# Mixture-of-experts tiles of two independent groups of 128 rows

### What is the reference?

```python
x = x + _L0_conv_ref(_ln_c(x), L0_conv_W_weight)
t = _to_tokens(x)
t = t + _L0_ffn_ref(_ln_t(t), Wr, W1, W2)
...
# inside _L0_ffn_ref: D, F, E, TOP_K = 128, 512, 8, 2
probs = softmax(xf @ Wr)
w, idx = top_k(probs, TOP_K)
for expert, (w1, w2, g) in enumerate(...):
    h = gelu(xf @ w1)
    acc = acc + g[:, None] * (h @ w2)
```

### What was edited?

Each of the two groups of 128 rows of a tile now has its own expert and its own place in DRAM. The filled regions are cut into groups of 128, so at most 53 tiles of two groups are needed in place of 56. A tile is loaded in two transfers. Since the groups can differ in expert, `up` runs its matmuls for each group of 128 columns, and `down` takes the weights by group. The registers for the experts' offsets are loaded twice in a pass. The loop runs 6 passes, and the last 5 tiles are written out, without turns and first layers of tiles beyond the last.

```diff
-MT, SUB = 256, 2
-REGION = TOK + MT
-SLOT_TILES = 2 * TOK // MT + E - 1
+ST, SUB = 128, 2
+MT = ST * SUB
+REGION = TOK + ST
+SLOT_TILES = -(-(2 * TOK // ST + E - 1) // SUB)
 UN = 8
-ITERS = SLOT_TILES // UN
+ITERS, LEFT = divmod(SLOT_TILES, UN)
 AHEAD = 3
-NTAB = SLOT_TILES + AHEAD
+NTAB = SLOT_TILES * SUB
...
             def load(m, r, it):
-                r0 = sp.value_load(table[0:1, ds(NTAB + m, 1)], min_val=0, max_val=SLOTS - MT)
+                r0 = [sp.value_load(table[0:1, ds(m * SUB + (NTAB + u), 1)], min_val=0, max_val=SLOTS - ST) for u in range(SUB)]
                 sp.wait_ge(s_ysc[r], it * (SUB * 16) + 16)
-                sp.dma_start(xg[r], slot_dram[ds(r0, MT), :].rearrange("(s p) w -> p s w", s=SUB)).then_inc(s_xg[r], 16)
+                for u in range(SUB):
+                    sp.dma_start(xg[r][:, u, :], slot_dram[ds(r0[u], ST), :]).then_inc(s_xg[r], 16)
...
             def up(i, r, w):
                 pe.wait_ge(s_xTc, i + 1)
-                for c in range(FC):
-                    hi = w1hi[:, ds(w + c * C, C)]
-                    lo = w1lo[:, ds(w + c * C, C)]
-                    dst = ps_h[r % 2][:, c // 2, (c % 2) * MT:(c % 2 + 1) * MT]
-                    xhi, xlo = xT[r % 4][:, 0:MT], xT[r % 4][:, MT:2 * MT]
-                    nc.tensor.matmul(dst, hi, xhi, start=True, stop=False)
-                    nc.tensor.matmul(dst, hi, xlo, start=False, stop=False)
-                    ins = nc.tensor.matmul(dst, lo, xhi, start=False, stop=True)
+                for u in range(SUB):
+                    xhi, xlo = [xT[r % 4][:, h * MT + u * ST:h * MT + (u + 1) * ST] for h in range(2)]
+                    for c in range(FC):
+                        hi = w1hi[:, ds(w[u] + c * C, C)]
+                        lo = w1lo[:, ds(w[u] + c * C, C)]
+                        dst = ps_h[r % 2][:, c // 2, (c % 2) * MT + u * ST:(c % 2) * MT + (u + 1) * ST]
+                        nc.tensor.matmul(dst, hi, xhi, start=True, stop=False)
+                        nc.tensor.matmul(dst, hi, xlo, start=False, stop=False)
+                        ins = nc.tensor.matmul(dst, lo, xhi, start=False, stop=True)
                 ins.then_inc(s_F1, 1)
 
             def down(i, r, w):
                 pe.wait_ge(s_split, i + 1)
                 pe.wait_ge(s_ye, i + 1)
-                hi = [w2hi[:, ds(w + c * C, C)] for c in range(FC)]
-                lo = [w2lo[:, ds(w + c * C, C)] for c in range(FC)]
                 for u in range(SUB):
+                    hi = [w2hi[:, ds(w[u] + c * C, C)] for c in range(FC)]
+                    lo = [w2lo[:, ds(w[u] + c * C, C)] for c in range(FC)]
...
+            def tiles(it, r0, count, ahead=UN):
+
+                w = experts((it * UN + r0) * SUB, min(count + AHEAD - 1, ahead) * SUB)
+                for k in range(count):
+                    r = r0 + k
+                    i = it * UN + r
+                    if k + AHEAD < ahead:
+                        pe.wait_ge(s_xTc, i + 2)
+                        turn(i + AHEAD, r + AHEAD, it)
+                    if k + 2 < ahead:
+                        pe.wait_ge(s_gelu, i + 1)
+                        up(i + 2, r + 2, w[(k + 2) * SUB:(k + 3) * SUB])
+                    down(i, r, w[k * SUB:(k + 1) * SUB])
+
             with pe.Fori(0, ITERS) as it:
-                w = experts(it * UN, UN + AHEAD - 1)
-                for r in range(UN):
-                    i = it * UN + r
-                    pe.wait_ge(s_xTc, i + 2)
-                    turn(i + AHEAD, r + AHEAD, it)
-                    pe.wait_ge(s_gelu, i + 1)
-                    up(i + 2, r + 2, w[r + 2])
-                    down(i, r, w[r])
+                tiles(it, 0, UN // 2)
+                tiles(it, UN // 2, UN // 2)
+            tiles(ITERS, 0, LEFT, LEFT)
```

More of the change, by code:

```diff
@@ L29 @@
 ROW = C + 2
-MT, SUB = 256, 2
-REGION = TOK + MT
-SLOT_TILES = 2 * TOK // MT + E - 1
+ST, SUB = 128, 2
+MT = ST * SUB
+REGION = TOK + ST
+SLOT_TILES = -(-(2 * TOK // ST + E - 1) // SUB)
 UN = 8
-ITERS = SLOT_TILES // UN
+ITERS, LEFT = divmod(SLOT_TILES, UN)
 AHEAD = 3
-NTAB = SLOT_TILES + AHEAD
+NTAB = SLOT_TILES * SUB
 HALVES, JH = 2 * CLIPS, J2 // 2
-NTHR = -(-TOK // MT)
-SLOTS = E * REGION + MT
+NTHR = -(-TOK // ST)
+SLOTS = E * REGION + ST
 NOWHERE = 1 << 20
@@ L45 @@
 EARLY = 2 * UN
+NLATE = NTAB - EARLY * SUB
 FIRST = 2 * CT * (CLIPS - 2)
-assert SLOT_TILES % UN == 0
-assert FIRST - E * (MT - 1) > MT * (EARLY - 1)
+assert FIRST - E * (ST - 1) > ST * (EARLY * SUB - 1)
+assert EARLY % UN == 0 and LEFT >= AHEAD
 UNITS = []
@@ L74, in constants @@
         e * REGION,
-        MT * np.arange(NTHR),
+        ST * np.arange(NTHR),
         (e[None, :] <= e[:, None]).ravel(),
@@ L191, in metaformer @@
         skip = sb("skip", [P2, E])
-        past = free[0:1, E * NTHR:E * NTHR + NTAB * E].rearrange("p (i e) -> p i e", e=E)
-        pastd = free[0:1, E * NTHR + NTAB * E:E * NTHR + 2 * NTAB * E].rearrange("p (i e) -> p i e", e=E)
+        past = free[0:1, E * NTHR:E * NTHR + NLATE * E].rearrange("p (i e) -> p i e", e=E)
+        pastd = free[0:1, E * NTHR + NLATE * E:E * NTHR + 2 * NLATE * E].rearrange("p (i e) -> p i e", e=E)
         tabf = sb("tabf", [1, 2, NTAB])
         table = sb("table", [1, 2 * NTAB + E], I32)
-        pad = sb("pad", [C, SUB, ROW])
+        pad = sb("pad", [C, ROW])
         def cells(room, at, n, count):
@@ L302, in _ @@
             for e in range(E):
-                r0 = sp.value_load(table[0:1, 2 * NTAB + e:2 * NTAB + e + 1], min_val=0, max_val=E * REGION - MT)
-                sp.dma_start(slot_dram[ds(r0, MT), :].rearrange("(s p) w -> p s w", s=SUB), pad[:]).then_inc(s_padw, 16)
+                r0 = sp.value_load(table[0:1, 2 * NTAB + e:2 * NTAB + e + 1], min_val=0, max_val=E * REGION - ST)
+                sp.dma_start(slot_dram[ds(r0, ST), :], pad[:]).then_inc(s_padw, 16)
             with sp.Fori(1, EARLY // UN) as it:
@@ L316, in _ @@
                     load(it * UN + r, r, it)
-            for r in range(AHEAD):
-                load(SLOT_TILES + r, r, ITERS)
+            for r in range(LEFT):
+                load(ITERS * UN + r, r, ITERS)
             for r in range(UN):
-                sp.wait_ge(s_ysc[r], 16 + SUB * 16 * ITERS)
-            sp.wait_ge(s_F1, SLOT_TILES + AHEAD - 1)
+                sp.wait_ge(s_ysc[r], 16 + SUB * 16 * (ITERS + (r < LEFT)))
+            sp.wait_ge(s_F1, SLOT_TILES)
             sp.wait_ge(s_F2, SLOT_TILES + 2)
@@ L343, in _ @@
             pool.wait_ge(s_pad, 1)
-            nc.gpsimd.memset(pad[:].bitcast(U32)[:, :, C:C + 1], NOWHERE).then_inc(s_pad, 1)
+            nc.gpsimd.memset(pad[:].bitcast(U32)[:, C:C + 1], NOWHERE).then_inc(s_pad, 1)
             pool.wait_ge(s_pad, 2)
-            share = -(-MT // (2 + UN))
+            share = -(-ST // (2 + UN))
             for i, s in enumerate(s_sc + s_ysc):
-                n = min(share, MT - i * share)
-                nc.gpsimd.dma_start(slot_dram[ds(E * REGION + i * share, n), :], pad[0:n, 0, :]).then_inc(s, 16)
+                n = min(share, ST - i * share)
+                nc.gpsimd.dma_start(slot_dram[ds(E * REGION + i * share, n), :], pad[0:n, :]).then_inc(s, 16)
             for k, (wf, hi, lo) in enumerate(((w1f, w1hi, w1lo), (w2f, w2hi, w2lo))):
@@ L403, in _ @@
                     combine(it * UN + r, r)
+            for r in range(LEFT):
+                combine(ITERS * UN + r, r)
         @block.scalar
@@ L522, in _, with tile @@
                 gelu(i, i)
+            def tile(it, r, more=True):
+                i = it * UN + r
+                if more:
+                    act.wait_ge(s_split, i + 1)
+                    gelu(i + 2, r % 2)
+                act.wait_ge(s_F2, i + 3)
+                act.wait_ge(s_ysc[r], it * (SUB * 16) + 16)
+                for u in range(SUB):
+                    ins = nc.scalar.activation(ysb[r][:, u, :], ps_y[r % 2][u], ACT.Copy,
+                                               scale=xg[r][:, u, C + 1:C + 2])
+                ins.then_inc(s_ye, 1)
             with act.Fori(0, ITERS) as it:
                 for r in range(UN):
-                    i = it * UN + r
[L526 to L533, removed]
+                    tile(it, r)
+            for r in range(LEFT):
+                tile(ITERS, r, r + 2 < LEFT)
         @block.tensor
@@ L659, in turn @@
             def turn(i, r, it):
-                pe.wait_ge(s_xg[r % UN], (it + r // UN) * 16 + 16)
+                pe.wait_ge(s_xg[r % UN], (it + r // UN) * (SUB * 16) + SUB * 16)
                 pe.sem_inc(s_tgo, 1)
@@ L696, in _ @@
             pe.wait_ge(s_idx, CLIPS + CREDIT)
-            first = experts(0, AHEAD - 1)
+            first = experts(0, (AHEAD - 1) * SUB)
             for i in range(AHEAD):
@@ L702, in _ @@
                 if i:
-                    up(i - 1, i - 1, first[i - 1])
+                    up(i - 1, i - 1, first[(i - 1) * SUB:i * SUB])
             pe.wait_ge(s_tab, 5)
-            with pe.Fori(0, ITERS) as it:
```

(48 more changed lines are left out.)

### Where does the old version spend its time?

The page is one execution under the profiler, slowest core; times in us unless marked ns, Lnnn a source line. Parts: engine busy times, 40 slices in busy tenths (PEclk is TensorE's granted clock), DMA queues, the critical chain, the costliest instruction groups (busy, mean ns, idle before and its releaser), DMA issues.

```text
span 484.6 us, 9415 instructions
## 1 busy us (share of the span) xinstructions
PE 323.6 (67%) x2925; PEld 265.0 (55%) x2926; DVE 323.8 (67%) x617; ACT 188.5 (39%) x353; POOL 271.0 (56%) x245
## 2 busy tenths in 40 slices
PE   2737944588589833614840576899999999994252
PEld 1633634247437710513830455789898989894242
DVE  0383598688868899877750323678777778783373
ACT  1202933541743452435420221556565656563000
POOL 5000291000677578777777777777777777776000
PEclk9999999665655665556885977999999999999555
DMA  8900000200311111141412222333333323230999
GB/s 225 305 0 2 0 0 1 68 0 0 102 43 39 32 43 34 44 117 55 129 44 60 68 58 63 93 88 94 92 87 87 85 79 87 77 87 7 240 290 259
DMA packets 50317, 39.76 MB, mean 82 GB/s; under 512 B 6431, under 2 KB 44877, under 8 KB 50299
## 3 DMA queue, kind: packets, MB, share of 16 engines
q1 hardware_dynamic: 39840, 21.85, 18.2%
q0 software_dynamic: 7488, 13.10, 8.9%
q10 hardware_dynamic: 2971, 4.60, 3.2%
HBM read 22.17 MB, written 18.27 MB: 83 GB/s over the span
## 4 chain that ended last, share of the span: by engine, by line
PE 36%; POOL 21%; DVE 15%; issue 13%; DMA 7%; SPq 4%; ACT 2%; POOLq 1%; DVEq 0%; ACTq 0%
POOL slot_rows L357 17%; DVE acc L837 4%; POOL expert_rows L385 4%; PE ps L551 4%; PE ps L675 4%; PE ps L676 4%; PE ps L677 4%; SPq L328 4%; PE ps L690 4%; PE ps L689 4%; PE ps L691 4%; DMA big<-in_L_ffn_W 3%; PE ps L586 3%; PE ps L664 2%; PE ps L565 2%
## 5 line engine op out<-in xcount | busy, mean ns | idle before, releaser
L357 POOL DMA_INDIRECT slot_rows<-rows,idx x112 | 123.5, 1103 | 85.7 <-DVE idx L921 52.2
L518 ACT ACTIVATE xc<-ps,zscale 128x1024 f32<-128x1024 f32 x58 | 64.6, 1114 | 104.6 <-PE ps L677 104.6
L689 PE MATMUL ps<-w2hi,xc 128*128 x448 | 79.1, 221 | 0.0
L690 PE MATMUL ps<-w2lo,xc 128*128 x448 | 78.9, 220 | 0.0
L691 PE MATMUL ps<-w2hi,xs 128*128 x448 | 78.8, 220 | 0.0
L1019 DVE TENSOR_SCALAR xc<-xc,hscale 128x1024 f16<-128x1024 f32 x57 | 43.1, 757 | 51.7 <-PE ps L691 51.7
L1021 DVE SCALAR_TENSOR_TENSOR xs<-xc,hscale 128x1024 f16<-128x1024 f32 x57 | 73.2, 1284 | 2.0
L385 POOL DMA_INDIRECT expert_rows<-xs,acc x56 | 63.4, 1132 | 19.2 <-issue 16.5
L675 PE MATMUL ps<-xs,w1hi 128*128 128x256 f16 x232 | 67.4, 291 | 0.2 <-DVE xs L1015 0.2
L676 PE MATMUL ps<-xs,w1hi 128*128 128x256 f16 x232 | 67.3, 290 | 0.0
L677 PE MATMUL ps<-xs,w1lo 128*128 128x256 f16 x232 | 67.2, 290 | 0.0
(11 more groups left out here) (155 smaller groups left out, 651.6 us busy)
## 6 DMA issues: line engine op xcount, KB each, us to landing
acc<-slot_rows SPq DMA_DIRECT2D x45, 130.0 KB, 2.2
xs<-in_x SPq DMA_DIRECT2D x4, 784.0 KB, 5.2
big<-expert_rows SPq DMA_DIRECT2D x8, 392.0 KB, 7.9
out<-x_all SPq DMA_DIRECT2D x8, 392.0 KB, 6.9
big<-in_L_ffn_W ACTq DMA_DIRECT2D x1, 2048.0 KB, 8.6
prod<-slot_rows SPq DMA_DIRECT2D x14, 130.0 KB
slot_rows<-rows,idx POOLq DMA_INDIRECT x112, 2.3
slot_rows<-pad SPq DMA_DIRECT2D x8, 130.0 KB
```

The source lines that it names most:

```text
L357: nc.gpsimd.indirect_dma_start(slot_dram, bass.IndirectOffsetOnAxis(idx[b][:, j, q:q + 1], 0), rows[b][:, j, q, :], None).then_inc(s_sc[b] ...
L518: nc.scalar.activation(hf[k].rearrange("p (u f) -> p u f", u=2), ps_h[k], ACT.Gelu, scale=zscale[:, 0:1]).then_inc(s_gelu, 1)
L689: nc.tensor.matmul(dst, hh, hi[c], start=(c == 0), stop=False)
L690: nc.tensor.matmul(dst, hh, lo[c], start=False, stop=False)
```

### How fast was the old version?

| | us |
|---|---|
| time, median of 3 (lowest to highest) | 488.09 (487.94 to 489.11) |
| the profiled execution's own time | 486.44 |
| its span | 484.6 |
| PE busy | 323.6 |
| DVE busy | 323.8 |
| ACT busy | 188.5 |
| POOL busy | 271.0 |
| POOL, scatters of token rows, x112 | 123.5 |

### Did it help?

Slower: a run takes 11.0% more time than it did.

The changed kernel takes 542.04 us (median of 4 runs, 537.16 to 543.16); the kernel before 488.01 us beside it (485.51 to 489.11). The ratio is 1.110, with a 95% interval of 1.102 to 1.118: 54 us slower. Every ratio here is taken over the runs in the chip's faster state alone, so it can differ a little from the ratio of the two medians beside it.

What follows compares the result with a forecast made beforehand. TensorE was taken to bound the expert stage from about 306 us; 11.9 us removed, against 2 us for the first layer and 4 to 5 for pauses, gave 5.5 less: 488.1 - 5.5 = 482.6, predicted 483 us, range 478 to 491.

Steps and rivals of the forecast that it cites:

- What bounds the stage: Expert stage: TensorE holds it from about 306 to 442 us; before that tiles wait for GpSimd's scatters, left unchanged.
- What is saved: After 306 us: three tiles (8.6 us) and three turns and two first layers in the written-out end (3.3): 11.9 us.
- First layer in 24 matmuls of 128 columns: TensorE's first layer: 24 x 0.056 against 1.29 us, adding 0.05 us a tile, 2 us over 42 tiles.
- Second load of offsets in a pass: Mid-pass loading: 0.7 to 0.8 us for each of five new pauses, 0.1 more on old ones, 4 to 5 us.
- every 20 ns instead of 28: TensorE's sequencer: the spacing at which instructions come after the change, with twice as many weight addresses from registers.
- the strongest way to slower: TensorE's sequencer can't keep up: a tile takes 0.3 us more instead of 0.05, adding 10.5 us, about 493 us.
- the end, from TensorE's last matmul on: After the expert stage: loads, sums and stores were to stay unchanged.

### Why was the prediction wrong?

The measured 542.0 us lies far above the predicted 483 us (478 to 491), and on the other side of the kernel before. The main cause is TensorE's sequencer. Each weight address taken from a register costs an instruction that the sequencer works off by itself, about 0.12 us; a tile has 33 of them after the change and had 17 before, and two waits for semaphores beside them. 35 x 0.119 = 4.2 us is above the 2.9 us that the array needs for a tile, 19 x 0.119 = 2.3 us is below it. That is 1.25 to 1.28 us more in each of some 42 tiles. Two runs show it from both sides: with all weight addresses fixed, the changed kernel took 479.1 us at 2.90 us a tile; with 33 register instructions a tile, and of the rest only the first layer in 128 columns, the kernel before took 547.5 us at 4.15 us a tile. That first layer by itself left it at 2.90 us a tile.

- **What bounds the stage.** Foretold: TensorE from 306 us on, GpSimd until then, whose scatters hold the tiles back. This held, but in the changed kernel it is TensorE's sequencer and not its array; the turn at which the hold ends stands at 306.26 us before and 305.66 us after.
- **What is saved.** Foretold: 11.9 us for three tiles and for the turns and first layers of tiles that don't exist. No run took this part alone. The whole of the stage behind 306 us fits it: 42 x 1.28 = 53.8 us for the register instructions, less 11.9, plus 2.0 us more of pauses in each of about five passes (36.44 - 8 x 4.15 = 3.2 us, against 24.15 - 8 x 2.87 = 1.2) make 52 us; the stage grew by 51.5.
- **First layer in 24 matmuls of 128 columns.** Foretold: 0.05 us a tile. Held: the kernel before with this alone had tiles of 2.90 us in place of 2.87, and the ratio of the times was 1.003 (0.997 to 1.009). The Trainium skill, "TensorE: Matmul & The Clock Gate", section "Wait — 56ns, not 53.3ns?", says that matmuls and weight loads go to the engine without the sequencer's microcode, and that a warm 128-column matmul takes 55.6 ns from start to start; the trace agrees with 0.056 us through whole tiles.
- **Second load of offsets in a pass.** Foretold: 0.7 to 0.8 us, so with 0.1 us on the old load and 0.4 for the columns some 1.2 to 1.3 us more a pass. With the first layer's addresses fixed a pass took 25.5 us in place of 24.15, 1.4 more. In the changed kernel itself the loads show as 0.90 and 1.58 us: matmuls start 0.09 us behind their register instructions there, so none are queued to hide a load behind (0.53 us before). Behind the pause of 1.57 us ahead of the turn at 402.32 us the granted clock fell to 1.2 GHz for about 3 us, and the next turn came 5.0 us later; but the one behind it came after 3.71, and the two tiles together took 8.71 us where two at full clock took 8.69 (420.22 to 428.91). The low clock cost nothing there, since the array wasn't the bound.
- **The step that failed.** The prediction averaged over all instructions ("every 20 ns instead of 28") and allowed a tile 0.05 us more, for the columns alone, with 0.3 us, 493 us in all, as the strongest way to slower. The mechanism named there was the right one, and its size was 1.28 us a tile. A matmul is nearly free to the sequencer and a register instruction costs about 0.12 us, so the mean over both says nothing. The Trainium skill, "Advanced Engine Details and Errata", section "Sequencer Loop", says that an engine's instruction is pushed into a queue, while the sequencer executes a control instruction itself. The trace agrees, with register arithmetic as a control instruction: its starts lie 0.112 to 0.124 us apart with one matmul or two between them. The cost adds up: where each matmul of the kernel before's second layer was given an address of its own, three took 0.36 us in the median.
- **Could it have been seen before?** Yes. The trace of the kernel before records its register instructions too, 0.112 us apart behind a simple one and 0.124 us behind a fused one. 16 more a tile at 0.12 us on top of 19 x 0.119 = 2.3 us make 4.2 us, far above 2.9. The rows of the matmuls don't show it, since these ran 0.056 us apart right behind one another: a second-layer matmul started 0.53 us behind its register instruction (median), so the sequencer had a reserve. The bunching was in the program: 8 of the 17 register instructions stood in the first half of the second layer, and its matmuls ran at full pace off the queue that the 1.3 us of the 256-column first layer had let fill. That pace was taken as one that could be kept up.
- **Without this cause** the forecast would probably still have been too good. With the first layer's addresses fixed, which leaves the old 17 register instructions a tile, the kernel took 488.7 us in one run, not 483; the kernel before itself varied from 480.7 to 489.3 us, so the gap isn't certain. In the two traces GpSimd's hold lets go at 307.95 us in place of 306.26 (over all eight traces it lies between 301.57 and 307.95, so this needn't be the change), the stage behind it is 3.2 us shorter (131.8 in place of 135.0) and not 5.5, and the end, from TensorE's last matmul on, is 3.7 us longer (47.0 in place of 43.3; more of it below). The last two were missed.

### What carries over to other kernels?

Count the register instructions in TensorE's program apart from the matmuls, one for each distinct register-addressed operand, with the semaphore waits, at about 0.12 us each as here, and compare the sum of a loop body with the array's time for it. Below it (19 of them, 2.3 us against 2.87) they were free; above it (27 and 35) they were the bound, and almost no idle time was charged to TensorE inside a tile, only starts that stand further apart. The starts of the sequencer's own instructions give the price from the trace of the kernel before. Cutting a tile in two with an address each doubles them even where the arithmetic stays the same, so an experiment with fixed addresses is a quick test of what such a change can bring at best.

### What did the runs show beside it?

A queue of matmuls builds up while the array runs at the lower clock. First busy times and granted clock of a stretch of the kernel after: the stretch, its length, busy us of PE, PEld, DVE, ACT and POOL with their counts, granted clock, DMA share, GB/s. Then TensorE's timeline shortly behind it.

```profile
403.60:406.60 3.00, 3.00 (x31) 3.00 (x30) 0.00 (x0) 1.11 (x1) 1.10 (x2) 0.50 0.25 72
```

```profile
408.39 0.22 PE L688 MATMUL ps<-xs,w1hi 128*128 128x128 f16 x1
408.44 0.22 PE L689 MATMUL ps<-xs,w1hi 128*128 128x128 f16 x1
408.50 0.22 PE L690 MATMUL ps<-xs,w1lo 128*128 128x128 f16 x1
408.61 0.23 PE L688 MATMUL ps<-xs,w1hi 128*128 128x128 f16 x1
...
408.95 0.23 PE L702 MATMUL ps<-w2hi,xc 128*128 x1
409.06 0.22 PE L703 MATMUL ps<-w2lo,xc 128*128 x1
```

At 0.50 of the full clock a matmul takes 0.107 us and the sequencer gets ahead: the second-layer matmuls of L703 start 0.09 us behind their register instructions before it, and 0.71 us at 406.67. When the clock is back at 2.4 GHz the first layer runs 0.056 us apart up to 408.50 us, and from there each new address shows. A stretch at full pace is thus no proof that the sequencer keeps up.

The end of the kernel, from the start of the last scatter on, is 42.9 us in the changed kernel (539.4 - 496.50, one trace of each kernel) and 40.2 us before (484.6 - 444.44). It goes with the 53-tile version, not with its speed: 42.7 us with all addresses fixed, 42.9 us with the first layer's fixed, 42.4 us with 256 columns, against 40.1 us in the kernel before with 128 columns and 39.3 and 39.8 us in its two versions with 33 register instructions. Loads and stores there are of the same size; the scratch arrays in DRAM have another size and so other addresses. Which of this costs the 2.7 us wasn't tried.
